# A second-layer recurrence run among the w_down products, and a shared expert cut into 32 stages

### What does this kernel compute?

```python
x = x + L0_ffn(L0_cond(x, cond))      # LSTM over 64 steps; quantised gate / up / down products, 768 wide
x = x + L1_ffn(L1_cond(x, cond))
# L1_cond: h = tanh(h @ Wh + x_t @ Wx + b), 64 steps
# L1_ffn on the 4096 tokens h:
#   p = softmax(h @ router_w + router_b); the two largest of 8 are kept as weights
#   shared = gelu(h @ sw1 + sb1) @ sw2 + sb2                       (256 -> 512 -> 256)
#   mixed  = sum over 8 experts of weight_e * (gelu(h @ rw1_e + rb1_e) @ rw2_e + rb2_e)
#   result = shared + mixed
```

### What was edited?

The second recurrence starts at the sixth pair of w_down products: each of the last 11 pairs carries 3 steps between its matmuls, 33 of 64 in all. The transposes of a pair go from PE and ScalarE to two transposing DMA transfers. ScalarE writes the high part of a step's state directly as the tanh in float16 and makes a second tanh in float32, from which VectorE takes the low part. The 31 steps left run two to a stage in 32 stages of the shared expert, each of one hidden part of 512 tokens, whose down products follow three stages later. Routing is done in 4 batches of 1024 tokens in place of 8 of 512, with 128 router and 36 counting matmuls in place of 192 and 112; the two largest logits are found by maximum and order, and the exponential is made from a tanh. Weight parts are loaded in an order of their own into two buffers that they share, 11 of 18 of them between the transposing transfers of the pairs, and split there on ScalarE and VectorE. The buffers of the units lie apart from what the recurrence uses.

```diff
+RNN_FROM = 5
+RNN_SLOTS = 3
+EARLY = (PAIRS - RNN_FROM) * RNN_SLOTS
+LAG = 3
+STAGES = 4 * SUPERS
+BATCH_AT = (0, 4, 9, 16)
+BT = 8
+PLACE_AT = 128
...
+PARTS = ((0, 0), (0, 1), (1, 0), (1, 1), (2, 0), (2, 1), (3, 0), (8, 0), (8, 1), (3, 1), (4, 0), (4, 1),
+         (5, 0), (5, 1), (6, 0), (6, 1), (7, 0), (7, 1))
+EARLY_PARTS = 11
+FILL_AT = (13, 15, 19, 21, 23, 25, 27)
...
+        def turns_before(m):
+            return sum(2 * (m > at + 1) + 3 * (m > at + 2) for at in BATCH_AT)
+        def up_use(m):
+            return m + turns_before(m)
+        def row_use(s, b):
+            m = BATCH_AT[s // 2] + 1 + s % 2
+            return min(m + 1, STAGES) + turns_before(m) + b
+        def weight_use(b):
+            return row_use(2 * b + 1, 1) + 1
         def col(c):
...
                     sp.dma_start(out_rows[tt, :, 4 * s:4 * s + 4, :],
                                  xn[tt * N:(tt + 1) * N, 4 * s:4 * s + 4, :]).then_inc(d_base, 16)
-            sp.wait_ge(o_lo, BLOCKS)
-            for q in range(SLOTS):
-                e = (q + E) % SLOTS
-                s1 = w1_v[:, e] if e < E else a["L1_ffn_sw1"].rearrange("(k p) c -> p k c", p=P)
...
+            def load_part(i):
+                e, m = PARTS[i]
+                if m:
+                    src = w2_v[:, e] if e < E else a["L1_ffn_sw2"].rearrange("(k p) c -> p k c", p=P)
+                else:
+                    src = w1_v[:, e] if e < E else a["L1_ffn_sw1"].rearrange("(k p) c -> p k c", p=P)
+                if i >= 2:
+                    sp.wait_ge(e_lo, i - 1)
+                sp.dma_start(stage[i % 2].rearrange("p (k c) -> p k c", k=HT if m else KD), src).then_inc(d_stage[i % 2], 16)
+            for n in range(PAIRS):
+                if n == RNN_FROM - 1:
+                    sp.wait_ge(x2_new, 1)
+                    load_part(0)
+                    load_part(1)
+                if n >= RNN_FROM and n - RNN_FROM + 2 < EARLY_PARTS:
+                    load_part(n - RNN_FROM + 2)
+                sp.wait_ge(x2_lo, n + 1)
+                for dst, src in ((xh_t, x2h[n % 2]), (xl_t, x2l[n % 2])):
+                    sp.dma_start_transpose(dst[:, 2 * n:2 * n + 2, :, :].rearrange("p j k c -> p (j k) c"),
+                                           src).then_inc(d_x2[n % 4], 16)
+            for i in range(EARLY_PARTS, len(PARTS)):
+                load_part(i)
+                if i - EARLY_PARTS < 4:
...
+            for s in range(SUPERS):
+                sp.wait_ge(d_rows[s], 128)
             def load(i, u):
                 tile = sp.value_load(unit_i[0:1, 1, ds(i, 1)], min_val=0, max_val=E * REGION // UROWS + DUMMY - 1)
                 sp.dma_start_transpose(xrt[u].bitcast(I16).rearrange("p (q r) -> p q r", r=UROWS),
                                        rows_dram.rearrange("(a r) c -> a r c", r=UROWS)[
                                            ds(tile, 1), :, 0:2 * D].rearrange("a r c -> (a r) c")).then_inc(u_turned[u], 16)
-                sp.dma_start(xr[u][:, :, 2 * D:ROW].bitcast(I16),
...
             def superchunk_rows(s, between=None):
-                pool.wait_ge(row_idx, s + 1)
-                pool.wait_ge(row_tail, 2 * s + 2)
-                pool.wait_ge(row_copied, 2 + 2 * s + 2)
-                pool.sem_inc(rows_go, 1)
-                for tt in range(4):
+                b, first = s // 2, 4 * (s % 2)
+                pool.wait_ge(row_idx, b + 1)
+                pool.wait_ge(row_tail, 2 * b + 2)
+                pool.wait_ge(bank_free, row_use(s, 1) + 1)
+                for tt in range(first, first + 4):
                     for j in range(TOP_K):
-                        to_rows(rows[:, tt, :].bitcast(I16), row_j[:, tt, j:j + 1], d_rows)
...
+            def rnn_x(t):
+                if t % 4 == 0:
+                    pe.wait_ge(d_x2[t // 4 % 4], 32 * (t // 16 + 1))
+                if t >= 2:
+                    pe.wait_ge(r_full, t - 1)
+                pe.matmul(ps[:, 4 + t % 2, 0:SC], brow1[:, :], sel1[:, :], start=True, stop=False, skip_group_check=True)
+                for o in range(KD):
                     for k in range(KD):
+                        cols = slice(k * D + o * P, k * D + (o + 1) * P)
+                        for w, v in ((rx_h, xh_t), (rx_l, xh_t), (rx_h, xl_t)):
+                            pe.matmul(ps[:, 4 + t % 2, o * N:(o + 1) * N], w[:, cols],
+                                      v[:, t // 2, k, t % 2 * N:(t % 2 + 1) * N], start=False, stop=False,
+                                      skip_group_check=True)
+            def rnn_h(t):
+                def state(low, k):
+                    if t == 0:
+                        return r0[:, low, k * N:(k + 1) * N]
+                    return (xl_t if low else xh_t)[:, (t - 1) // 2, k, (t - 1) % 2 * N:((t - 1) % 2 + 1) * N]
+                if t:
...
+            for n in range(4, PAIRS):
+                pe.wait_ge(x2_new, n - 3)
+                if n == RNN_FROM:
+                    rnn_x(0)
+                for it in range(IT):
+                    if n % 4 == 0:
+                        pe.wait_ge(o_lo, IT * (n // 4) + it + 1)
+                    mm = down_products(n // 4, n % 4, it)
+                    if it == IT - 1:
+                        mm.then_inc(down, 1)
+                    if n >= RNN_FROM and it % 2:
+                        rnn_step((n - RNN_FROM) * RNN_SLOTS + it // 2)
+            def hidden_up(m):
+                c, ht = m // 4, m % 4
+                use = up_use(m)
+                if ht == 0:
+                    pe.wait_ge(r_lo, SUPER_T * (c + 1))
+                if use >= 3:
+                    pe.wait_ge(bank_free, use - 2)
+                n = 0
+                for k in range(KD):
+                    for low, v in ((0, xh_t), (1, xh_t), (0, xl_t)):
+                        at = E * EXP + low * 1024 + k * H1 + ht * P
+                        mm = pe.matmul(ps[:, use % 3, :], big16[:, at:at + P], v[:, 4 * c:4 * c + 4, k, :],
+                                       start=n == 0, stop=n == 5)
+                        n += 1
+                mm.then_inc(up1, 1)
+            def hidden_down(m):
+                c, ht = m // 4, m % 4
+                pe.wait_ge(split_lo, 2 + m + 1)
+                if ht == 0:
+                    pe.wait_ge(added, 2 * c + 1)
+                for tt in range(4):
+                    for hp, wp in ((0, 0), (0, 1), (1, 0)):
+                        at = E * EXP + 2048 + wp * 1024 + ht * D
+                        pe.matmul(ps[:, 3 + tt // 2 * 3, (tt % 2) * D:(tt % 2 + 1) * D],
+                                  h1(hp, ht)[:, tt * P:(tt + 1) * P], big16[:, at:at + D],
+                                  start=ht == 0 and hp == 0 and wp == 0 and tt % 2 == 0, stop=False,
+                                  skip_group_check=True)
+                if ht == 3:
+                    pe.wait_ge(bank_free, weight_use(c // 2) + 1)
+                    for b in range(2):
...
+            def router(b):
+                pe.wait_ge(r_lo, 2 * SUPER_T * (b + 1))
+                if b:
+                    pe.wait_ge(carried, b + 1)
+                for tt in range(BT):
                     n = 0
                     for k in range(KD):
+                        for parts, v in ((2, xh_t), (1, xl_t)):
...
+            def places(b):
+                pe.wait_ge(route_c, b + 1)
+                pe.matmul(ps[:, 7, PLACE_AT:PLACE_AT + BT * E], tri16[:, :], chosen[:, :, :], start=True, stop=False,
+                          skip_group_check=True)
+                for back in range(1, BT + 1):
+                    mm = pe.matmul(ps[:, 7, PLACE_AT + back * E:PLACE_AT + (BT + 1) * E], ones16[:, :],
+                                   chosen[:, 0:BT + 1 - back, :], start=False, stop=back == BT, skip_group_check=True)
                 mm.then_inc(placed_sum, 1)
...
+            def row_turn(s, b):
+                use = row_use(s, b)
+                if use >= 3:
+                    pe.wait_ge(bank_free, use - 2)
+                for t2 in range(2):
+                    for part_, v in enumerate((xh_t, xl_t)):
+                        for k in range(KD):
+                            at = t2 * 512 + part_ * D + k * P
+                            mm = pe.transpose(ps[:, use % 3, :].bitcast(F16)[:, at:at + P], v[:, 4 * s + 2 * b + t2, k, :],
+                                              ident16[:, :])
...
+            for m in range(STAGES + LAG):
+                t = EARLY + 2 * m
+                if m < STAGES:
+                    hidden_up(m)
+                if t < T:
+                    rnn_step(t)
+                if m in BATCH_AT:
+                    router(BATCH_AT.index(m))
+                if m - 1 in BATCH_AT:
+                    b = BATCH_AT.index(m - 1)
+                    places(b)
+                    row_turn(2 * b, 0)
+                    row_turn(2 * b, 1)
+                if m - 2 in BATCH_AT:
+                    b = BATCH_AT.index(m - 2)
+                    row_turn(2 * b + 1, 0)
```

(191 more changed lines are left out.)

557 lines of the change are left out of this document (134 added, 423 removed).

### What did one profiled run look like?

How to read it: one execution, slowest core, us unless ns; L and a number is a source line. 1 busy time by engine, 2 the same in 40 slices (tenths; PEclk the granted TensorE clock), 3 DMA queues, 4 the chain that set the end, 5 groups by cost and what they waited for, 6 DMA issues and landing times.

```text
span 1001.7 us, 30420 instructions
## 1 busy us (share of the span) xinstructions
PE 861.4 (86%) x10780; PEld 649.3 (65%) x10781; DVE 656.3 (66%) x1538; ACT 522.7 (52%) x963; POOL 224.0 (22%) x179
## 2 busy tenths in 40 slices
PE   5878898996997877797889799999994999999992
PEld 4878888884443333343778666666663888888882
DVE  5566667787544999799665466666673666565561
ACT  4455555665444999587556555555551333233330
POOL 1000000000000000000000014444337666657654
PEclk9999999998999899999899999999997999999997
DMA  6920111120000000000001323344324678777763
GB/s 166 193 49 16 21 21 21 23 45 1 1 0 1 1 0 0 1 1 0 1 1 43 119 78 90 111 130 132 128 79 123 132 105 106 101 102 102 100 87 43
DMA packets 104636, 61.83 MB, mean 62 GB/s; under 512 B 73457, under 2 KB 98436, under 8 KB 104582
## 3 DMA queue, kind: packets, MB, share of 16 engines
q1 hardware_dynamic: 88686, 37.81, 17.8%
q0 software_dynamic: 15856, 23.27, 12.6%
q10 hardware_dynamic: 40, 0.01, 0.0%
HBM read 19.19 MB, written 28.27 MB: 47 GB/s over the span
## 4 chain that ended last, share of the span: by engine, by line
PE 59%; DVE 17%; ACT 9%; issue 8%; DMA 3%; POOL 1%; DVEq 1%; SPq 1%; ACTq 0%; POOLq 0%
PE ps L621 11%; PE ps L860 11%; PE ps L877 10%; PE ps L547 6%; PE ps L647 5%; PE ps L705 4%; PE ps L799 4%; PE ps L763 3%; DVE maxes L1377 2%; ACT big L935 2%; DVE cstate L1258 2%; DVE big L1261 2%; ACT big L929 2%; DVE big L1397 2%; DVE big L1266 2%
## 5 line engine op out<-in xcount | busy, mean ns | idle before, releaser
L1156 ACT ACTIVATE tmp<-ps,b_t 128x256 f32<-128x256 f32 x156 | 65.4, 470 | 158.7 <-PE ps L860 155.1
L492 POOL DMA_INDIRECT out<-tmp,wt_l x78 | 125.0, 1602 | 82.2 <-issue 47.3
L621 PE MATMUL ps<-xh,wt_h 128*128 (+1 forms) x288 | 112.0, 389 | 30.5 <-DVE maxes L1377 22.4
L446 POOL MEMSET wt_l<- 128x532 f16 x1 | 0.5, 541 | 552.9 <-PE ps L647 552.9
L547 PE MATMUL ps<-big 128*128 128x64 f16 x3072 | 102.6, 194 | 19.4 <-DVE big L1266 16.7
L860 PE MATMUL ps<-xl,big 128*128 128x256 f16 x936 | 111.2, 277 | 9.3 <-DMA xl<-rows 8.2
L547 PEld LDWEIGHTS ps<-big 128*128 128x128 f16 x3072 | 95.8, 98 | 28.8 <-DVE big L1266 25.9
L621 PE MATMUL ps<-xh,wt_l 128*128 (+1 forms) x288 | 111.5, 387 | 0.0
L621 PE MATMUL ps<-xl,wt_h 128*128 (+1 forms) x288 | 111.2, 386 | 0.0
L1377 DVE TENSOR_REDUCE maxes<-big x72 | 87.7, 1220 | 35.5 <-ACT big L1007 28.7
L877 PE MATMUL ps<-big,xl 128*128 x936 | 108.4, 273 | 0.0
(11 more groups left out here) (239 smaller groups left out, 1649.3 us busy)
## 6 DMA issues: line engine op xcount, KB each, us to landing
tmp<-in_L_ffn_rw SPq DMA_DIRECT2D x16, 512.0 KB, 4.4
out<-xn SPq DMA_DIRECT2D x16, 256.0 KB, 5.2
rows<-wt_l POOLq DMA_DIRECT2D x1, 1862.0 KB
xn<-in_x SPq DMA_DIRECT2D x2, 768.0 KB, 8.7
out<-tmp,wt_l POOLq DMA_INDIRECT x78, 3.8
big<-in_L_cond_Wx SPq DMA_DIRECT2D x1, 1024.0 KB, 5.3
big<-in_L_cond_Wh SPq DMA_DIRECT2D x1, 1024.0 KB, 7.6
xn<-in_x SPq DMA_DIRECT2D x2, 512.0 KB, 6.4
```

Source lines behind the costliest of these rows:

```text
L492: pool.indirect_dma_start(out[:, :], bass.IndirectOffsetOnAxis(dst_i[:, at:at + 1], 0), yr[u][:, h * D:(h + 1) * D], None, bounds_check=T ...
L621: mm = pe.matmul(o, w[:, piece, k * P:(k + 1) * P], r[x][:, k, :, :], start=n == 0, stop=n == 5)
L1156: ins = act.activation(hfr[u % 2][:, ht * UROWS:(ht + 1) * UROWS], ps[:, 2 * (u % 2) + b, (ht % 2) * UROWS:(ht % 2 + 1) * UROWS], ACT.Gelu ...
```

### How long did it take before?

| | |
|---|---|
| time, median of 3 runs | 1005.93 us (1005.5 to 1007.26) |
| the profiled execution: time, span | 1003.4 us, 1001.7 us |
| busy: PE, VectorE (DVE), ScalarE (ACT), GpSimd (POOL) | 861.4, 656.3, 522.7, 224.0 us |
| chain of waits, share by engine | PE 59%, DVE 17%, ACT 9%, issue 8%, DMA 3% |
| w_down products of one pair, 36 matmuls (L647) | 3.93 us in the chain |
| transposes of one pair, 8 matmuls (L661) | 0.85 us in the chain |
| one recurrence step, 24 matmuls (L705) | 0.82 us in the chain, one begins every 1.66 us where steps run alone |
| shared expert, one of four hidden parts: up (L763), down (L799) | 1.29 us, 1.31 us in the chain |
| row transposes of one superchunk, 16 matmuls (L789) | 0.91 us in the chain |
| tanh of one step (L1079), its split on VectorE (L1466, L1468) | 274 ns, 227 and 293 ns |
| scatter of one tile's rows on GpSimd (L454) | x64, 1177 ns |
| turn of a 128 x 512 float16 tile by DMA, in the LSTM stage | x32, 2.5 us to landing |
| one weight part, 512 KB, by DMA | 4.4 us to landing |

### What did the forecast say?

PE, then the recurrence's latency, then PE again bound 480 to 773 us. Pairs and turn to 602 us, stages with chains and waits to 751, units at 753 against 773: 20 us gained, 984 us predicted, between 963 and 1000.

### Did it help?

Change in run time: -2.5%.

| | before | changed |
|---|---|---|
| time, median | 1005.83 us (1005.5 to 1007.26) | 980.39 us (979.33 to 981.92) |
| ratio, 95% interval | | 0.9746 [0.9729, 0.9762] |
| profiled execution: time, span | 1003.4, 1001.7 us | 980.56, 978.8 us |
| first w_down product to first unit | 480.4 to 773.4 us: 293.0 | 481.4 to 751.0 us: 269.6 |
| first unit to the end of the span | 228.3 us | 227.8 us |

The kernel became 25 us faster. The profiled execution of the kernel before was 2.4 us under its median, so spans differ by less (22.9 us) than times. All of the gain lies between the first w_down product and the first unit.

The account below looks back on a forecast made before the run.

Parts of the forecast that it names:

- The units and the tail unchanged, 228 us: From 773 us on in the kernel before, the units and the tail were expected to stay unchanged at 228 us.
- A pair with three steps takes 7.6 us, because ScalarE and VectorE do weights, sum and next tanh in one order; the first step waits some 9 us: w_down pairs: 7.6 us each from ScalarE and VectorE order, PE needing 6.4; first step waits 9 us, eleven pairs take 84.
- PE loses the pair transposes, 16 x 0.85 = 13.6 us: In the w_down pairs, PE was to lose 13.6 us of transposes, 0.85 us for each of 16 pairs.
- The last pair's turn holds ScalarE 7 us: After the last w_down pair, its turning transfer was to hold ScalarE 7 us more, up to 602 us.
- The stages: 131 us on PE, 8 us for routing chains, two waits of 5 us for scatters, 149 us in all: The 32 stages: 131 us on PE, perhaps 8 for batches' vector chains, two scatter waits of some 5 each, ending at 751.
- Scatter and table end inside, and the units begin 2 us behind the stages: At the end of the stages: scatter and unit table end inside, units begin about 2 us later, 753 against 773 us.
- A slower kernel if transposing transfers and weight parts pace each pair at 11 us: In the pairs: transfers (2.5 us each) and weight parts (4.4) pace 11 us; scatter waits double; about 1020 us; slower chance 0.06.

### Why the time was right, and where its steps were not

The change gained 25 us (1005.8 to 980.4, ratio 0.9746), and the forecast was 984. The main cause is twofold, in about equal parts: the stages of the shared expert no longer run in loops, and the last routing batch comes early enough for its scatters to end under the stages.

- **The stages in place of the looped superchunks, about 14 us.** With the recurrence and the routing batches put back to about where they lay before, and all else changed, 14 of the 25 us stayed (0.9859), and by the trace they lie between the first up product of the shared expert and the first unit: 178.4 us with 52 steps against 197.2 with 56, while the time ahead of that grew by 3.9 us for the four steps more. The kernel before, with nothing but its superchunk loops written out on three engines and the exponential made from a tanh, gained 13 us (0.9865), and the same stretch took 185.1 us with 56 steps; the tanh alone gained nothing (1.0008). The changed kernel has no such loops. A superchunk took 23.5 us with the loops and 21.4 without. Of these 2.1 us the trace shows 1.5: PE waited 0.8 us for the state behind the first gelu, ahead of which ScalarE loaded its table anew in each turn (1283 ns), and 0.35 us at the branch, and the first matmuls, with register addresses, took 0.4 us longer. The load alone does not make that wait: with the router matmuls in one block, all eight loads stayed, the wait was gone, and the kernel before gained 7 us. That the 14 us of the one run are the same as the 13 of the other is likely, and not shown: the changed stages also have some 140 routing matmuls fewer, and no run put the loops back into the changed kernel. The Trainium skill, "ScalarE activation tables: per-element evaluation and per-set limits", section "Table sets in the compiler and the runtime", says that table loads are placed per block. The trace agrees: with the exponential gone there was still one load in each of the 7 turns of the loop, and with the loops written out one in all.
- **The recurrence run ahead, about 11 us.** That is what went when 12 steps in place of 33 were early and the batches late. Most of it is that the last routing batch comes early, and its scatters, fills and unit table end under the stages: with that batch alone ten stages later PE stood 13.8 us for the rows of the first unit, in place of 2.2, and the kernel lost 9 us by the times and 6 by the trace; with all batches late PE stood 13.5 us. The overlap with the w_down products is the smaller part: with the 33 steps behind those products the kernel lost 2 to 3 us, or 5 us by the trace against a run that, like it, did not lose time on the first batch's scatters.

The steps of the forecast, one by one:

- *The units and the tail unchanged, 228 us.* 227.8 us measured.
- *A pair with three steps takes 7.6 us, because ScalarE and VectorE do weights, sum and next tanh in one order; the first step waits some 9 us.* 7.29 us measured, in just that order; from the matmuls of the first step to those of the second 7.8 us passed (506.1 to 513.9), 5.7 of them a wait of PE. The pairs ended at 591 us, forecast 595. PE itself was nearer to its limit than forecast: a step with its bias matmul took it 0.97 us and not 0.82, so a pair some 6.8 us and not 6.4.
- *PE loses the pair transposes, 16 x 0.85 = 13.6 us.* This step fails. The 0.85 us is that of a pair in the chain of the kernel before that ran at half the clock (granted 0.50 from 523 to 526 us). At full clock the pairs stood 4.37 us apart with 3.93 us of products, so a pair's transposes took 0.44. And in the changed kernel, with 12 sets of them put back on PE, the pairs ended at the same 590.4 us, for PE's weight loads waited about that long (0.3 and 0.2 us) for the state in each pair anyway. The stretch at half the clock, with columns as in the views by stretch:

```profile
523.00:526.00 3.00, 2.81 (x18) 2.26 (x19) 0.78 (x2) 0.24 (x1) 0.00 (x0) 0.50 0.00 0
```

- *The last pair's turn holds ScalarE 7 us.* The last steps of the pairs ended at 591.4 us and ScalarE took the next state at 601.7: 10.3 us, with a table load of 1.28 in it. Pairs that ended 4 us sooner made up for it, so that the stages began at 602 as forecast. That these two errors cancelled is luck.
- *The stages: 131 us on PE, 8 us for routing chains, two waits of 5 us for scatters, 149 us in all.* From 601.7 us to the end of the last matmul, at 748.7, it was 147.0 us. PE was busy 136.5 of them. Two stretches at half its clock added some 4 us to that, an estimate from the chain of waits (6 matmuls that take 1.29 us took 2.59 and 2.56, 12 that take 1.31 took 2.72), so the 131 us nearly hold. PE stood still for 10.5 us and not 18. One wait for scatters came, not two: a scatter followed the last after 1.3 us, not 1.5; VectorE stood 5.65 us, PE 2.4, and PE then ran at half its clock, 1.2 GHz, until about 644 us. With the second and third batch one stage later the kernel took 975.4 us, so wait and clock were worth 5 us. The fourth batch took more than its share of the 8 us: with the unit table behind it VectorE's chain ran from 688 to 706 us, PE was busy 16.2 of 22 us, and its clock fell again, to 0.50 from 706 to 711 us. The Trainium skill, "TensorE: Matmul & The Clock Gate", section "Part 1: The HAM clock gate (the "warmup" mystery)", describes a clock that is throttled by default and released by activity. These two places agree, with granted clocks of 0.70 and 0.74 behind the first.
- *Scatter and table end inside, and the units begin 2 us behind the stages.* The last add ended at 748.6 + 1.3 us and the first unit began at 751.0; the last fill was issued at 742.7 us.
- *A slower kernel if transposing transfers and weight parts pace each pair at 11 us.* They did not: a turning transfer landed after 2.4 to 2.5 us and a weight part after 4.2, within the 7.29 us of a pair.

So the time was right because the sum was made of what PE has left to do in the new order, stage by stage, with its waits, and because errors of a few us on either side cancelled. Where the 25 us come from it had in part only. The end of scatter and table under the stages was in it. The transposes that PE loses, which it named first, gave nothing in the new order, and the overlap some 5 us. What the loops cost the old superchunks, 13 us of the kernel before, was not in it.

### What carries over to other kernels?

Before a gain is put down to new overlap, the loop that held the work should be written out by itself: here that alone gave 2.1 us in each turn, of which a wait behind a table load, a branch and register addresses in matmuls are 1.5. Work that ends a stage for another engine (here scatters and fills on GpSimd, some 45 us from the first scatter of a batch to the last fill) is worth running ahead even when PE gains little time where it now runs. And a stall of PE costs more than its length where the matmuls behind it run at half the clock, here up to 5 us for a wait of 2.4.

### What did the runs show of the hardware that was not expected?

- Eight 128 x 128 transposes more in each of 12 pairs, about 5 us of PE work at the 0.45 us that a set took, left the end of the pairs where it was (590.4 us).
- A recurrence step alone, with the state written in float16 by ScalarE and the x products issued ahead, goes at 1.22 us on average over 33 steps, against 1.66 us before.
- In the profiled executions a difference of 1.5 us in when the last scatter landed went with whether PE lost its clock: with the scatters landed by 636.5 us PE waited 0.8 us and kept it, with 638.0 us it waited 2.4 us and then ran about 4 us at half.
- GpSimd's scatter of one tile mostly takes 0.97 us and the next starts 0.30 us later, so that the 16 of the first batch took 21 us (613.7 to 634.8 us).
